# Attention sums on ScalarE, query deviations on VectorE, and the second routing in two parts, in a fused attention and mixture-of-experts kernel

## The chip, the cores and the metric

The kernel runs on one core of one Trainium2 chip. The metric is the device time of one execution in microseconds. A core has a matmul engine (TensorE, PE in the rows), a vector engine (VectorE, DVE), an engine for functions of one input (ScalarE, ACT), a general engine (GpSimd, POOL) and a queue engine (SyncE, SP). Each works through its own list of instructions in order. They wait for one another by semaphores: `wait_ge(sem, n)` holds an engine until others have raised `sem` to `n`.

## The reference

The model has 1,024 tokens (4 batches of 256) of 256 columns, and a context of the same shape. Four blocks follow each other, each added to `x`:

```python
x = x + fp8_matmul(layernorm(x), ctx)                    # block 1
x = x + moe(layernorm(x), E=32, K=4) + shared            # block 2
x = x + gamma * attention(layernorm(x), ctx, ctx, 8 heads)  # block 3
x = x + moe(layernorm(x), E=8, K=2) + shared             # block 4
...
qk = jnp.einsum('bhdq,bhdl->bhql', qh, kh) * scale       # attention, heads along the tokens
sm = jax.nn.softmax(qk, axis=-1)
ret = jnp.einsum('bhql,bhdl->bhdq', sm, vh)
```

In a mixture block a router gives every token logits over the experts; the K largest are kept, the token goes through these K small gated networks, and their outputs are summed with weights. A shared network, which every token goes through, is added.

## The kernel before, in words

Tokens lie in 8 tiles of 128. Every engine has one straight program, so the order of the work is the order in which these programs are written, and semaphores tie them together. The kernel calls the first mixture block `L0` and the second `L1`.

**Routing** (`routing`, on TensorE and VectorE). TensorE turns the normalised rows (`turn_rows`), ScalarE copies them out (`router_copies`), TensorE multiplies them by the router (`logits`). VectorE, once all eight tiles' logits are there, finds the largest, their positions and a mask of chosen experts (`mask`); TensorE counts and sums the masks; VectorE works out at which slot each token stands, and builds one-hot rows; TensorE multiplies these into a table of tokens (`tokens`, `tab`). GpSimd then gathers the tokens of each expert tile by the table (`gathers`, L443), after its part of the shared steps.

**Shared steps** (`shared_steps` on TensorE, `early_shared` and `after_shared` on the others). The shared network is cut into steps of one half network and one tile: 8 for `L0`, 16 for `L1`. `n_early` steps go with GpSimd's help during the routing, `n_mid` steps follow the token matmuls, the rest of `L1` comes after the expert tiles.

**Expert tiles** (`tiles`): 48 for `L0`, 20 for `L1`, of two blocks of 64 tokens each.

**Return.** GpSimd gathers the results back (`gather_back`, L457), one gather for each tile and choice, with two under way in `L0` and three in `L1`. VectorE adds them with their weights (`combine`; `take(t)` is that for the four rows of tile `t` of `L0`).

**Attention.** 8 tiles of 4 heads, 32 heads in all. Per tile, VectorE's `queries` works out mean and deviation and normalises the queries with the scale folded in. TensorE's `scores` come for a pair of heads, VectorE takes each head's maximum (`head_max`, L907), ScalarE the exponentials (`softmax_exp`, L601); TensorE transposes them (`turn_p`, L1223), ScalarE copies them out (`pT_copy`, L608). TensorE's `values` (L1236) then multiplies a tile's four heads by the values and, against a matrix of ones (L1241), gives the sums of the exponentials, already spread over 32 rows a head. `tile_out` on VectorE takes the reciprocal of these 256 columns, multiplies and adds. In between, at heads written out in tables, VectorE does the takes (`between`), and GpSimd works out the deviations of five pairs of tiles (`by_pool`): of tiles 4, 5 and 6, 7 for the queries (`SCALE`), of 0 to 5 for the layernorm of block 4 (1.0). VectorE picks each result up three heads later. The layernorm of the last pair follows the last tile's output.

TensorE's list repeats for each pair `p` of heads:

```python
turn_p(2 * p); turn_p(2 * p + 1)
if p + 2 < nheads // 2:
    scores(p + 2)
if p >= 2 and p % 2 == 0:
    values(p // 2 - 1)
```

## Time and profile before

| | us |
|---|---|
| median of 3 runs | 468.29 (465.24 to 471.99) |
| profiled execution, time | 462.66 |
| profiled execution, span from first to last instruction | 460.9 |
| TensorE busy | 359.1 (78%) |
| VectorE busy | 286.1 (62%) |
| ScalarE busy | 193.2 (42%) |
| GpSimd busy | 156.1 (34%) |

Busy time is an average over stages that have different limits. What a stage waits for is read from the timeline (instructions in order of time, with the idle time before each and what ended it) and from the table of stretches, which gives each engine's busy time and TensorE's granted clock. A granted clock of 1.00 is 2.4 GHz and 0.50 is 1.2 GHz. Matmuls are pipelined, so a busy TensorE is not one at its peak.

### The profile page before, as it was taken

To read this page: it belongs to the slowest core of one execution; us is meant where nothing else is said; L and a number is where in the kernel's file an instruction comes from. 1 tells how busy PE (TensorE), PEld (TensorE's weight loads), DVE (VectorE), ACT (ScalarE), POOL (GpSimd) and SP (SyncE) were. 2 spreads that over 40 slices of the span, in tenths; PEclk is the share of its full clock that TensorE was granted. 3 is DMA by queue.
4 is the path that set the end of the run, shared out by engine and by line. 5 is a ranking of instruction groups with operands and counts; after the bars stand their busy time and mean duration, and the time that the engine had idled before them with its cause. 6 is when DMAs were issued, how large, how long until landed. Compare 5 with 4: busy or idle time off the path is not lost.

```text
span 460.9 us, 8192 instructions
## 1 busy us (share of the span) xinstructions
PE 359.1 (78%) x2335; PEld 201.3 (44%) x2335; DVE 286.1 (62%) x793; ACT 193.2 (42%) x401; POOL 156.1 (34%) x237
## 2 busy tenths in 40 slices
PE   0003296779999999999993767978787889999894
PEld 0002183534555555455552434545465545544462
DVE  3999828825555555555556877788868335555374
ACT  1301243354555555555531434556642155554421
POOL 2160202463333333333006664562122423330273
PEclk9999999999999999999997557979999599999998
DMA  8999980065223223335532230278102112331143
GB/s 250 357 313 270 349 226 0 1 193 174 92 93 93 93 91 93 93 92 143 167 116 74 86 88 28 70 206 256 35 21 72 46 48 92 92 93 58 58 148 104
DMA packets 33803, 57.31 MB, mean 124 GB/s; under 512 B 4241, under 2 KB 20497, under 8 KB 33761
## 3 DMA queue, kind: packets, MB, share of 16 engines
q1 hardware_dynamic: 26577, 40.48, 28.4%
q0 software_dynamic: 5568, 15.21, 12.2%
q10 hardware_dynamic: 1616, 1.11, 0.8%
q8 instruction: 21, 0.34, 0.3%
q14 instruction: 21, 0.17, 0.1%
HBM read 44.72 MB, written 12.06 MB: 123 GB/s over the span
## 4 chain that ended last, share of the span: by engine, by line
PE 56%; DVE 18%; DMA 12%; POOL 6%; issue 5%; ACT 3%; DVEq 0%; SPq 0%; POOLq 0%; ACTq 0%
PE bank L1136 19%; PE bank L1163 12%; DMA arena<-m_ys,back 8%; PE bank L1147 5%; POOL arena L457 3%; PE bank L1025 3%; PE bank L1127 3%; PE bank L1074 2%; PE bank L1211 2%; DMA xg<-m_xn,tab 2%; DMA x_sb<-x 1%; DVE arena L912 1%; DVE att_nm L907 1%; PE bank L1223 1%; PE bank L1036 1%
## 5 line engine op out<-in xcount | busy, mean ns | idle before, releaser
L1136 PE MATMUL bank<-arena,xT 128*64 x272 | 111.2, 491 | 1.2 <-ACT xT L566 1.2
L1139 PE MATMUL bank<-xn,xT 128*64 128x384 f32 (+1 forms) x272 | 111.2, 491 | 0.0
L443 POOL DMA_INDIRECT xg<-m_xn,tab x68 | 65.4, 962 | 119.7 <-PE bank L1127 114.0
L1163 PE MATMUL bank<-arena,hT 96*64 (+1 forms) x272 | 70.3, 380 | 1.7 <-DVE hT L834 1.6
L1166 PE MATMUL bank<-xn,hT 96*64 96x256 f32 (+1 forms) x272 | 70.4, 380 | 0.0
L457 POOL DMA_INDIRECT arena<-m_ys,back x48 | 47.7, 994 | 64.2 <-DMA m_ys<-ysb 40.8
L559 ACT ACTIVATE xn<-arena 128x768 f32 (+1 forms) x68 | 56.2, 827 | 22.0 <-issue 22.0
L859 DVE TENSOR_TENSOR hh<-sg,bank 128x192 f32<-128x192 f32 (+1 forms) x71 | 24.8, 350 | 61.4 <-ACT sg L582 61.4
L1163 PEld LDWEIGHTS bank<-arena,hT 96*64 96x64 f32 (+1 forms) x272 | 34.8, 135 | 38.1 <-issue 27.6
L566 ACT ACTIVATE xT<-bank 128x256 f32<-128x256 f32 x71 | 27.3, 384 | 45.1 <-PE bank L1127 44.9
L601 ACT ACTIVATE arena<-bank,att_nm 128x256 f32<-128x256 f32 x64 | 26.9, 479 | 44.3 <-DVE att_nm L907 44.3
L828 DVE COPY xn<-arena 96x512 f32 (+1 forms) x68 | 28.8, 423 | 23.4 <-issue 23.4
L1136 PEld LDWEIGHTS bank<-arena,xT 128*64 128x64 f32 x272 | 31.3, 136 | 23.1 <-issue 14.0
L846 DVE COPY ysb<-bank 128x256 f32<-128x256 f32 x68 | 28.9, 425 | 13.3 <-PE bank L1166 6.8
L582 ACT ACTIVATE sg<-bank 128x192 f32<-128x192 f32 (+1 forms) x71 | 23.2, 327 | 32.1 <-PE bank L1139 29.5
L1223 PE MATMUL bank<-ident,arena 128*128 128x128 f32 x128 | 23.2, 317 | 16.4 <-ACT arena L608 13.9
L1025 PE MATMUL bank<-arena 128*128 128x352 f32 (+1 forms) x84 | 35.6, 554 | 0.0
L1166 PEld LDWEIGHTS bank<-xn,hT 96*64 96x64 f32 (+1 forms) x272 | 34.8, 135 | 0.0
L1139 PEld LDWEIGHTS bank<-xn,xT 128*64 128x64 f32 x272 | 31.3, 136 | 0.0
L1147 PE MATMUL bank<-ident,hh 128*96 128x128 f32 (+1 forms) x142 | 29.8, 292 | 0.5 <-DVE hh L859 0.5
L834 DVE COPY hT<-bank 96x256 f32<-96x256 f32 (+1 forms) x71 | 29.4, 414 | 1.2 <-PE bank L1147 1.1
L1147 PEld LDWEIGHTS bank<-ident,hh 128*96 128x96 f32 (+1 forms) x142 | 12.3, 125 | 40.8 <-issue 37.9
(166 smaller groups left out, 563.1 us busy)
## 6 DMA issues: line engine op xcount, KB each, us to landing
arena<-w_gu SPq DMA_DIRECT2D x3, 3456.0 KB, 15.1
m_ys<-ysb SPq DMA_DIRECT2D x68, 128.0 KB, 1.7
...
xg<-m_xn,tab POOLq DMA_INDIRECT x68, 2.9
```

The costliest lines, as they stand in the source:

```text
L443: nc.gpsimd.indirect_dma_start(out=xg[:, b, :], out_offset=None, in_=xn_d[L.name], in_offset=bass.IndirectOffsetOnAxis(ap=d["tab"][:, s:s ...
L457: nc.gpsimd.indirect_dma_start(out=back_rows[L.name][:, t, k, :], out_offset=None, in_=ys_d[L.name], in_offset=bass.IndirectOffsetOnAxis(a ...
L559: nc.scalar.activation(second[L.name][0][:, s % 2, :], arena[:, bass.ds(off, L.gu)], ACT.Copy).then_inc(m["gu_second"], 1)
L828: V.tensor_copy(second[L.name][1], arena[0:L.J, bass.ds(off + L.gu, 2 * H)]).then_inc(m["dn_second"], 1)
L834: V.tensor_copy(hT[0:L.J, s % 2].rearrange("p a m -> p (a m)"), bank[4 + s % 2][0:L.J, 0:2 * P]).then_inc(m["hT_copied"], 1)
L846: V.tensor_copy(ysb[:, s % BUFS, :], bank[6 + s % 2][:, 0:H]).then_inc(m["y_copied"], 1)
L1025: ins = T.matmul(bank[4 + n % 2][:, 0:2 * J2], RS[L.name]["xT"][:, t, c, :], arena[:, at:at + 2 * J2], start=(c == 0), stop=(c == C - 1))
L1136: T.matmul(bank[2 + s % 2][0:BLOCK, 0:2 * J2], xT[:, s % 2, c, 0:BLOCK], arena[:, bass.ds(off + c * 2 * J2, 2 * J2)], start=(c == 0), stop ...
L1139: return T.matmul(bank[2 + s % 2][BLOCK:P, 0:2 * J2], xT[:, s % 2, c, BLOCK:P], gu2[:, s % 2, cols], start=(c == 0), stop=(c == C - 1), ti ...
L1147: ins = T.transpose(bank[4 + s % 2][0:L.J, a * P:(a + 1) * P], hh[:, s % 2, a * L.J:(a + 1) * L.J], ident[:])
L1163: T.matmul(bank[6 + s % 2][0:BLOCK, 0:H], hT[0:L.J, s % 2, a, 0:BLOCK], arena[0:L.J, bass.ds(off + L.gu + a * H, H)], start=(a == 0), stop ...
L1166: ins = T.matmul(bank[6 + s % 2][BLOCK:P, 0:H], hT[0:L.J, s % 2, a, BLOCK:P], dn2[:, a * H:(a + 1) * H], start=(a == 0), stop=(a == 1), ti ...
```

## The change

It touches four places.

1. **Both routings** make the choice in two parts: `L0` the first four tiles and then the others, `L1` the first six and then two. The later tiles' logits go to another bank.
2. **Attention.** Each exponential also sums its row (`accum_out`). VectorE takes the reciprocal of a tile's 8 columns of sums (`head_inverses`), TensorE spreads them over rows by a matmul with the identity at the start of `values`, and `tile_out` multiplies by the result, in two passes. All query deviations run on VectorE, the normalising on ScalarE. The takes stand at heads 3 to 19 (`takes`), pairs of queries at heads 4, 12 and 19 (`by_pair`), GpSimd keeps three deviations, at heads 22, 24 and 28. The last two layernorms of block 4 are made one at a time.
3. **Shared steps of `L1`**: 1 early and 1 in the middle, instead of 4 and 3, so that 14 instead of 9 come after the expert tiles.
4. **Two gathers under way** in both returns, and no deviation between the gathers of `L0`.

```diff
+    L0.known, L1.known = NT // 2, NT - 2
...
-        rows_back = [sem(f"rows_back{i}") for i in range(3)]
-        under_way = {"m0": 2, "m1": 3}
+        rows_back = [sem(f"rows_back{i}") for i in range(2)]
 
         def returned(L, t, k):
 
-            j, n = t * L.K + k, under_way[L.name]
-            earlier = NT * L0.K // 2 if L is L1 and j % n < 2 else 0
-            return rows_back[j % n], 16 * (earlier + j // n + 1)
+            j = t * L.K + k + (NT * L0.K if L is L1 else 0)
+            return rows_back[j % 2], 16 * (j // 2 + 1)
...
-        n_early = {"m0": 4, "m1": 4}
-        n_mid = {"m0": 1, "m1": 3}
+        n_early = {"m0": 4, "m1": 1}
+        n_mid = {"m0": 1, "m1": 1}
...
-        by_pool = {5: ((4, 5), SCALE), 12: ((0, 1), 1.0), 14: ((6, 7), SCALE), 20: ((2, 3), 1.0), 28: ((4, 5), 1.0)}
+
+        by_pair = {4: (2, 3), 12: (4, 5), 19: (6, 7)}
+        by_pool = {22: (0, 1), 24: (2, 3), 28: (4, 5)}
...
-            gather_back(L0, (5, lambda: deviations(0)))
-            for i in range(1, len(by_pool)):
+            gather_back(L0)
+            for i in range(len(by_pool)):
                 deviations(i)
...
-                                         bias=nm[:, g % 4, q:q + 1]).then_inc(p_raw, 1)
+                                         bias=nm[:, g % 4, q:q + 1],
+                                         accum_out=sum_sb[:, t % 2, q, h:h + 1]).then_inc(p_raw, 1)
...
+            def queries(n, tiles):
+                act.wait_ge(chain_ready, n)
+                for t in tiles:
+                    normalise(t, q_ready)
...
+                if g in by_pair:
+                    queries(3 + sorted(by_pair).index(g), by_pair[g])
...
+                cut = L.known
+                for a, b, held in ((0, cut, bank[2]), (cut, NT, bank[3])):
+                    n, lg = b - a, held[:, 0:NT * E].rearrange("p (t e) -> p t e", t=NT)
+                    dve.wait_ge(m["logits"], b)
...
+            def head_inverses(t):
+                dve.wait_ge(p_raw, 2 * HPT * (t + 1))
+                if t >= 2:
+                    dve.wait_ge(av_done, t - 1)
+                V.reciprocal(inv_sb[:, t % 2], sum_sb[:, t % 2]).then_inc(inv_ready, 1)
+
             def tile_out(t):
                 dve.wait_ge(av_done, t + 1)
-                V.reciprocal(inv_sb, bank[6 + t % 2][:, H:2 * H]).then_inc(inv_ready, 1)
-                dve.wait_ge(inv_ready, t + 1)
-                V.scalar_tensor_tensor(out=att_sb, in0=bank[6 + t % 2][:, 0:H], scalar=gamma_sb[:], in1=inv_sb,
-                                       op0=ALU.mult, op1=ALU.mult).then_inc(att_ready, 1)
+                V.tensor_scalar(att_sb, bank[6 + t % 2][:, 0:H], gamma_sb[:], None, ALU.mult).then_inc(att_raw, 1)
+                dve.wait_ge(att_raw, t + 1)
+                V.tensor_tensor(att_sb, att_sb, bank[6 + t % 2][:, H:2 * H], ALU.mult).then_inc(att_ready, 1)
                 dve.wait_ge(att_ready, t + 1)
...
-            def queries(tiles, deviations=False):
-
-                if not deviations:
-                    link(statistics(tiles))
-                    inverse_deviation(V, link, tiles, SCALE)
-                normalise(tiles, q_ready)
+            def queries(tiles):
+
+                link(statistics(tiles))
+                inverse_deviation(V, link, tiles, SCALE)
+                negated_means(tiles[0], tiles[-1] + 1, chain_ready)
...
-            between = {0: lambda: take(2), 1: lambda: take(3), 2: lambda: queries([2, 3]), 4: lambda: take(4),
-                       5: lambda: take(5), 12: lambda: take(6), 14: lambda: take(7)}
+            takes = {3: 2, 4: 3, 9: 4, 12: 5, 16: 6, 19: 7}
             for g in range(nheads):
-                if g in between:
-                    between[g]()
+                if g in takes:
+                    take(takes[g])
+                if g in by_pair:
+                    queries(by_pair[g])
                 if g in by_pool:
-                    statistics(by_pool[g][0]).then_inc(stats_ready, 1)
+                    statistics(by_pool[g]).then_inc(stats_ready, 1)
                 if g - 3 in by_pool:
-                    group_tiles, scale = by_pool[g - 3]
-
                     dve.wait_ge(rstd_ready, sum(k <= g - 3 for k in by_pool))
-                    if scale == SCALE:
-                        queries(group_tiles, True)
-                    else:
-                        normalise(group_tiles, M["m1"]["xn_ready"])
+                    normalise(by_pool[g - 3], M["m1"]["xn_ready"])
                 if g + 4 < nheads:
                     head_max(g + 4)
+                if g % HPT == HPT - 1:
+                    head_inverses(g // HPT)
                 if g % HPT == 2 and g > HPT:
                     t = g // HPT - 1
                     tile_out(t)
                     dve.wait_ge(x3_ready, t + 1)
+            layernorm([NT - 2], last_ready)
             tile_out(NT - 1)
             dve.wait_ge(x3_ready, NT)
-            layernorm([NT - 2, NT - 1], M["m1"]["xn_ready"])
+            layernorm([NT - 1], last_ready)
...
-                        pe.wait_ge(att_ready, NT)
-                        shared_steps(L, "early", 0, n_early[L.name], 0, 2)
+                        shared_steps(L, "early", 0, n_early[L.name], 0, 1)
                         turn_rows(L, 3)
...
-                        o = bank[2][:, t * E:(t + 1) * E]
+                        o = bank[2 if t < L.known else 3][:, t * E:(t + 1) * E]
...
-                shared_steps(L, "early", 0, N, first, N + 1)
+                shared_steps(L, "early", 0, N, 1, N + 1)
+                begun = 0 if L is L0 else 1
+                shared_steps(L, "after", 0, n_mid[L.name], 0, begun)
                 for a in range(NT * K):
                     pe.wait_ge(m["onehots"], a + 1)
                     ins = T.matmul(bank[0][:, 0:L.tiles], r["pos1"][:, a, :], r["til1"][:, a, :], start=(a == 0),
                                    stop=(a == NT * K - 1))
                 ins.then_inc(m["tokens"], 1)
-                shared_steps(L, "after", 0, n_mid[L.name], 0, n_mid[L.name] + 1)
+                shared_steps(L, "after", 0, n_mid[L.name], begun, n_mid[L.name] + 1)
...
-                pe.wait_ge(pT_ready, HPT * (t + 1))
+                pe.wait_ge(inv_ready, t + 1)
                 if t >= 2:
                     pe.wait_ge(att_ready, t - 1)
+                for q in range(2):
+                    for h in range(HPT):
+                        T.matmul(bank[6 + t % 2][h * HEAD:(h + 1) * HEAD, H + q * P:H + (q + 1) * P],
+                                 inv_sb[:, t % 2, q, h:h + 1].broadcast_to([P, HEAD]), ident[:], start=True, stop=True,
+                                 tile_position=(0, h * HEAD))
+                pe.wait_ge(pT_ready, HPT * (t + 1))
                 for k in range(2):
                     for h in range(HPT):
                         rows = slice(h * HEAD, (h + 1) * HEAD)
                         at = (t % 2) * P + h * HEAD
-                        T.matmul(bank[6 + t % 2][rows, 0:H], vT[:, t // 2, k, at:at + HEAD], pT_sb[:, (HPT * t + h) % (2 * HPT), k, :],
+                        ins = T.matmul(bank[6 + t % 2][rows, 0:H], vT[:, t // 2, k, at:at + HEAD], pT_sb[:, (HPT * t + h) % (2 * HPT), k, :],
                                  start=(k == 0), stop=(k == 1), tile_position=(0, h * HEAD))
-                for k in range(2):
-                    for h in range(HPT):
-                        rows = slice(h * HEAD, (h + 1) * HEAD)
-                        ins = T.matmul(bank[6 + t % 2][rows, H:2 * H], ones32[:, 0:HEAD], pT_sb[:, (HPT * t + h) % (2 * HPT), k, :],
-                                       start=(k == 0), stop=(k == 1), tile_position=(0, h * HEAD))
                 ins.then_inc(av_done, 1)
```

Two places show how the order moves. First VectorE around the queries of tiles 2 and 3, in the attention. Before, L656 normalises the pair itself and two maxima (L907) of earlier heads stand between it and the first head of the pair; L875 are the sums of takes:

```order
L292 TENSOR_TENSOR nt<-nt,rstd 128x2
L294 SCALAR_TENSOR_TENSOR rstd<-nt,rstd 128x2
L656 TENSOR_SCALAR xn<-x_sb,mv,rstd 128x256 x2
L907 TENSOR_REDUCE att_nm<-bank 128x2 x2
L875 SCALAR_TENSOR_TENSOR x_sb<-arena,rw,x_sb 128x256 x4
L907 TENSOR_REDUCE att_nm<-bank 128x2
L875 SCALAR_TENSOR_TENSOR x_sb<-arena,rw,x_sb 128x256 x4
L648 BN_STATS st<-x_sb 128x6 x2
L651 BN_AGGR mv<-st 128x2 x2
```

```order
L297 TENSOR_TENSOR nt<-nt,rstd 128x2
L299 SCALAR_TENSOR_TENSOR rstd<-nt,rstd 128x2
L707 SCALAR_TENSOR_TENSOR nmr<-mv,rstd 128x2
L934 TENSOR_REDUCE att_nm<-bank 128x2 x3
L945 TENSOR_SCALAR arena<-bank,gamma_sb 128x256
L947 TENSOR_TENSOR arena<-arena,bank 128x256
L949 TENSOR_TENSOR x_sb<-x_sb,arena 128x256
L934 TENSOR_REDUCE att_nm<-bank 128x2
L941 RECIPROCAL arena<-arena 128x8
```

In the change L707 ends the chain, the normalising is gone from VectorE, and the three maxima (L934) that follow at once are of heads 8, 9 and 10, all of tile 2; the takes stand ahead of the chain.

Second TensorE in the second routing, from the count of tiles (the `cmp` row) to the first expert tile. L1014, L1025 and L1036 are a shared step's transposes, first and second matmuls, L1102 the token matmuls:

```order
L1097 MATMUL bank<-cmp,ones 1x40
L1014 MATMUL bank<-ident,hh 88x128 x2
L1025 MATMUL bank<-arena 128x352 x2
L1036 MATMUL bank<-arena,hT 128x256 x2
L1014 MATMUL bank<-ident,hh 88x128 x2
L1036 MATMUL bank<-arena,hT 128x256 x2
L1102 MATMUL bank<-arena 128x20 x16
L1025 MATMUL bank<-arena 128x352 x2
L1014 MATMUL bank<-ident,hh 88x128 x2
L1025 MATMUL bank<-arena 128x352 x2
L1036 MATMUL bank<-arena,hT 128x256 x2
L1014 MATMUL bank<-ident,hh 88x128 x2
```

```order
L1131 MATMUL bank<-cmp,ones 1x40
L1044 MATMUL bank<-ident,hh 88x128 x2
L1066 MATMUL bank<-arena,hT 128x256 x2
L1055 MATMUL bank<-arena 128x352 x2
L1138 MATMUL bank<-arena 128x20 x16
L1044 MATMUL bank<-ident,hh 88x128 x2
L1066 MATMUL bank<-arena,hT 128x256 x2
L1163 MATMUL bank<-ident,xg 128x128 x2
```

In the change one step's second half stands there (L1044, L1066), the middle step's first matmuls (L1055) come ahead of the token matmuls (L1138), and after those only its second half is left before the first tile's transposes (L1163).

## Rows read from the trace of the kernel before

**Rows 1.** Stretches: bounds, length; busy time (count) by engine; PEclk, DMA share, GB/s.

```profile
247.00:277.30 30.30, 16.53 (x84) 10.65 (x88) 24.23 (x75) 9.31 (x22) 18.89 (x20) 0.52 0.31 87
277.30:331.10 53.80, 44.21 (x396) 25.99 (x388) 42.15 (x78) 29.68 (x69) 22.16 (x66) 0.89 0.45 126
357.00:367.00 10.00, 8.29 (x30) 4.84 (x29) 3.69 (x19) 1.40 (x4) 4.64 (x5) 0.53 0.19 52
```

**Rows 2.** Timeline, first routing: start, length, instruction, idle before it.

```profile
58.32 3.60 PE L1074 MATMUL bank<-rw,arena 128*128 128x32 f32 x16
...
67.17 0.42 DVE L738 TENSOR_TENSOR lg<-bank,rb 128x256 f32<-128x256 f32 x1 [8.87 <-PE bank L1074]
...
71.42 1.90 DVE L752 TENSOR_REDUCE m<-arena 128x256 bf16<-128x1024 f32 x1
```

**Rows 3.** Groups by shape: busy us, mean ns of one, idle before.

```profile
L601 ACT ACTIVATE arena<-bank,att_nm 128x256 f32<-128x256 f32 x64 | 26.9, 479 | 44.3 <-DVE att_nm L907 44.3
...
L912 DVE RECIPROCAL arena<-bank 128x256 f32<-128x256 f32 x8 | 14.0, 1745 | 0.0
...
L488 ACT ACTIVATE xn<-x_sb,nmr,rstd 128x256 f32<-128x256 f32 x16 | 8.2, 588 | 19.8 <-DVE nmr L684 11.5 <-POOL nmr L415 8.4
...
L656 DVE TENSOR_SCALAR xn<-x_sb,mv,rstd 128x256 f32<-128x256 f32 x16 | 6.0, 411 | 2.3 <-POOLq L467 2.0
```

**Rows 4.** Timeline, VectorE, queries of tiles 2 and 3.

```profile
269.29 0.74 DVE L648 BATCH_NORM_STATS2 st<-x_sb 128x6 f32<-128x256 f32 x2
...
272.78 0.73 DVE L656 TENSOR_SCALAR xn<-x_sb,mv,rstd 128x256 f32<-128x256 f32 x2
```

**Rows 5.** Timeline, TensorE in the attention.

```profile
273.29 2.08 PE L1211 MATMUL bank<-arena,xn 32*128 32x256 f32 x8 [1.33 <-issue]
...
285.06 0.63 PE L1223 MATMUL bank<-ident,arena 128*128 128x128 f32 x4 [3.32 <-ACT arena L608]
...
293.38 1.13 PE L1211 MATMUL bank<-arena,xn 32*128 32x256 f32 x8
294.45 1.07 PE L1236 MATMUL bank<-arena 128*32 128x256 f32 x16
```

**Rows 6.** Timeline, VectorE at the end of the attention.

```profile
336.44 0.73 DVE L656 TENSOR_SCALAR xn<-x_sb,mv,rstd 128x256 f32<-128x256 f32 x2 [1.64 <-POOLq L467]
```

**Rows 7.** Timeline, second routing up to the first expert tile.

```profile
346.86 0.22 DVE L740 COPY lg<-bank 128x64 f32<-128x64 f32 x1 [2.78 <-PE bank L1074]
...
349.87 0.29 DVE L752 TENSOR_REDUCE m<-arena 128x64 bf16<-128x128 f32 x1
...
359.87 0.18 DVE L797 CAST tab<-bank 128x20 uint32<-128x20 f32 x1
...
360.81 1.05 POOL L443 DMA_INDIRECT xg<-m_xn,tab  x1 [2.51 <-DVE tab L797]
...
372.93 0.51 PE L1136 MATMUL bank<-arena,xT 128*64 x1 [0.56 <-ACT xT L566]
```

**Rows 8.** Timeline, tail.

```profile
433.76 1.35 PE L1025 MATMUL bank<-arena 128*128 128x352 f32 x4
...
436.15 1.35 PE L1025 MATMUL bank<-arena 128*128 128x352 f32 x4
...
453.48 1.13 PE L1036 MATMUL bank<-arena,hT 88*128 88x256 f32 x4 [0.47 <-ACT hT L511]
...
456.91 0.48 DVE L875 SCALAR_TENSOR_TENSOR x_sb<-arena,rw,x_sb 128x256 f32<-128x256 f32 x1 [0.94 <-DMA arena<-m_ys,back]
```

**Rows 9.** Timeline, small VectorE instructions of the second routing and the tail.

```profile
350.93 0.07 DVE L762 DVE_READ_ACCUMULATOR junk<-thr,cnt 8x1 f32 x1
...
431.92 0.20 DVE L974 RECIPROCAL s<-s 128x8 f32<-128x8 f32 x1
```

**Rows 10.** Part 6 of the page: transfers, count, median us from issue to landing.

```profile
xg<-m_xn,tab POOLq DMA_INDIRECT x68, 2.9
...
arena<-m_ys,back POOLq DMA_INDIRECT x48, 2.8
```

92 lines of the change are left out of this document (54 added, 38 removed).

## The prediction

> **What bounds the kernel now.** I read the span stage by stage, then the engine that the others wait for in each stage. The loops over the expert tiles, in the two expert stages, are not touched. What moves is around them: the first routing, the attention, the second routing, and the tail after the last expert tile.
>
> In the attention VectorE is the busiest engine: 42.15 of 53.8 us in its main part, against 29.68 for ScalarE; so 11.65 us of idle time is left there [rows 1]. TensorE looks fuller (44.21) only because it runs part of the time at the lower of its two clock levels. The reader is to see in [rows 5] that a gap of 3.32 us while TensorE waited for ScalarE is one of many: 8 score matmul records take 2.08 us at 273.29 (1.2 GHz) and 1.13 us at 293.38 (2.4 GHz). In the second routing TensorE and VectorE take turns, and the first expert tile starts at 372.93 although its rows' gather was issued at 360.81 [rows 7]: between the two stand three shared-expert steps on TensorE. The tail is a race of two queues that end together: TensorE's last shared step ends at 453.48 + 1.13 = 454.61, VectorE's last sum, which waits for the last gather, at 456.91 + 0.48 = 457.39 [rows 8].
>
> **First routing, in halves.** VectorE waits 8.87 us for the logits of all eight tiles and then works from 67.17 to 71.42 + 1.90 = 73.32, 6.15 us [rows 2]. The first four tiles' logits are there at 58.32 + 3.60 = 61.92 [rows 2]; half of the work, 3.1 us, now fits into 61.9 to 67.2. The second half has the same number of instructions on half the columns, so the mask comes 2.9 us earlier (bounds: 2.0, if the fixed part of each instruction weighs, and 3.1). Behind it TensorE, ScalarE, GpSimd and the first gather follow each other step by step up to the first expert tile, and nothing of them is there earlier for another reason, so they move with the mask. I take **-2.9**.
>
> **Attention, VectorE's work.** Per token tile the reciprocal over 256 columns (1.745 us) becomes one over 8 columns (0.20 [rows 9]) and one more pass over 256 columns, of about 0.41 like the normalising [rows 3]: -1.14 a tile, for the six tiles whose output falls into the main part -6.8. The query deviations of tiles 4, 5 and 6, 7 come from GpSimd to VectorE: a pair's statistics and chain take 272.78 - 269.29 = 3.5 us [rows 4], 3.7 with the negated means, where VectorE now pays the statistics, about 1.0, and the normalising, 0.73 [rows 4]; +2.0 a pair, +4.0. One take more lies in this part (four sums of 0.48 [rows 8], +2.0), because takes 4 to 7 stand at heads 9 to 19. So 42.15 becomes about 41.3: nothing is gained there.
>
> **Attention, what VectorE waits for.** Now the order counts. At heads 4, 12 and 19 VectorE takes, computes a query pair, and the next maximum but at most one is of a head of that pair. ScalarE's normalise (0.588 [rows 3]), TensorE's scores, the values, two transposes and the next scores all stand behind that chain on their queues. TensorE has by then been empty for 6 us or so (take 2.0 + pair 3.7), more than the 3.32 us gap after which the values and transposes ran at 1.2 GHz. At that level the way from the end of the chain to the second pair's maximum is 0.6 + scores 2.1 + values and broadcasts 2.8 + two transposes 2.4 + 1.0 for the first head of the next scores = 8.9 us (score and value records of [rows 5], those at 2.4 GHz doubled); VectorE has two maxima, 1.4 us, to fill it with. That is 7.5 us idle, three times, less 1.9 at the third where statistics and a small reciprocal fill: 20.6. At 2.4 GHz it is 0.6 + 4.15 - 1.4 = 3.3 each, 8 in all. In the table of before the query chains ran on GpSimd eight heads ahead, and VectorE's 11.65 us were mostly waits for gathers. I take 17, nearer to the slow end because of the clock column (0.52 and 0.53 in two stretches where TensorE had idled, though 0.89 over the main part [rows 1]): 41.3 + 17 - 53.8 = +4.5. The main part also starts some 1.0 late, since the takes no longer fill the first waits.
>
> The end of the attention loses a little too. VectorE waits 1.64 us for GpSimd's last chain, until 336.44 [rows 6]; that wait stays, and the small reciprocal of the last tile, for which TensorE's last values wait, now stands behind it. After it come two single-tile layernorms of about 3.3 us (a pair's 3.5 + 0.73, less one tile's statistics and normalising) in place of one for the pair, and two shorter outputs: +1.0. Attention in all **+6.5** (bounds -2, with 8 us idle, and +11, with 20.6 and ends that slip by 1 more).
>
> Here a rule of the Trainium skill speaks against the change. The row says that the same normalising takes 411 ns on VectorE and 588 ns on ScalarE [rows 3]. The page "ScalarE: Activation LUTs" (Rules for kernel authors) says to put additions and multiplications on VectorE rather than ScalarE. By that rule the five chains before scores would each be 0.18 us shorter if they had stayed, 0.9 us in all; the row agrees in direction.
>
> **Sums by ScalarE.** The trace has no exponential with an accumulated sum. The only accumulator it shows costs VectorE a second record of 0.07 us [rows 9]. 64 exponentials might cost nothing; at most each loses its overlap with the next and takes its full 0.479 plus 0.07 instead of 26.9 / 64 = 0.42 [rows 3], 0.13 more; of the 64 only those on the chain count, about 24, so 3 us. A gain is excluded, since the exponential itself stays. I take **+1**, nearest to the 0.07. TensorE's ones matmuls become broadcasts of half the columns, about -0.5 a tile, which is in the 2.8 above.
>
> **Second routing.** The last layernorm ends at 346.86 - 2.78 = 344.08; mask at 349.87 + 0.29 = 350.16, table at 359.87 + 0.18 = 360.05, gather at 360.81, first tile at 372.93, which is 28.85 after the layernorm [rows 7]. Now six tiles' choice (6/8 of 3.3, 2.5) is made while the last pair's logits come (2.8), and about 1.3 follows: mask at +4.1 instead of +6.1. From mask to table it was 9.9 us with GpSimd's shared steps stretching VectorE's small passes; with one step in place of four I take 9.0. Gather +0.8, landing 2.9 [rows 10], turn and copy 0.9: first tile at 4.1 + 9.0 + 0.8 + 2.9 + 0.9 = 17.7. TensorE's one middle step is over by then, its first half having moved ahead of the token matmuls. That is **-11.1** (bounds -8, if the step still ends last, and -12).
>
> TensorE comes to the first tile without the long run that brought its clock back: before, it was at 0.53 from 357 to 367 [rows 1] and the middle steps paid for it. Half of some 6 us of matmul time is now paid by the tiles: **+3** (0 to 3.5).
>
> **Tail.** Of 16 shared steps 5 fewer are done before the tiles, so 14 instead of 9 come after. A step takes 436.15 - 433.76 = 2.39 us of TensorE with no gap [rows 8]. The last ends at 454.61 + 5 x 2.39 = 466.6; an add and two sums make 468.0, against 457.39: **+10.6**. Two gathers under way instead of three cost nothing here: sixteen of 2.8 us [rows 10], two at a time, are some 23 us, and the 14 steps over them are 33. Were that cover gone, the slower gathers would end some 2 us later than now.
>
> **The sum.** -2.9 + 6.5 + 1 - 11.1 + 3 + 10.6 = +7.1. The profiled execution took 462.66 us (span 460.9), so 469.8 there; the median of the three runs shown is 468.29, 5.6 above it, and on that scale I forecast **475.4 us**, +1.5%. A measurement of this kernel tells 2%, 9.4 us, from no change.
>
> **Rivals.**
> 1. *TensorE keeps 2.4 GHz and the waits close* (chance 0.22). For it: the clock is back at 1.00 for most of the span, and the waits that go were 11.65 us. Then the attention is at -1 to -2 and the cold start at +1: 466. Against it: [rows 5]. The page "TensorE: Matmul & The Clock Gate" (Part 1) would side with it: it puts the penalty of ramping below 1% of a kernel's span, 4.6 us here. The trace disagrees so far: the first 30 us of the attention alone stand at 0.52 [rows 1].
> 2. *Slower by over 2%: ScalarE becomes the link* (0.20). If the sums cost 0.13 each and the normalises queue in front of transposed copies, all three gaps reach 7.5 us: attention +11, sums +3, the rest as above: 468.3 - 2.9 + 11 + 3 - 11.1 + 3 + 10.6 = 482. It decides from about 0.1 us per exponential.
> 3. *The moved steps are hidden* (0.08). If TensorE's steps in the tail overlapped the last expert tiles, or the second routing saved 13, with rival 1's attention: about 457. Against it: the tail's steps follow each other without a gap, so five more cannot hide.
>
> **How the numbers follow.** My forecast has 0.50, with its own range 470 to 481. The range 463 to 485 takes in most of rivals 1 and 2 and leaves out rival 3 and the ends. Faster by over 2% (under 458.9): rival 3 and a corner of 1, 0.08. Slower by over 2% (over 477.7): rival 2 and a third of the forecast, 0.37. Within: 0.55.
>
> **What would show it.** In the profile after: the first mask 3 us earlier; three TensorE gaps of 6 us before score matmuls, with 1.2 GHz behind them; an attention about 6 us longer from first take to last layernorm; 17 to 18 us from there to the first tile; 14 tail steps of 2.39 us, with VectorE's last sums waiting for TensorE and not for a gather. I am wrong if VectorE's waits in the attention stay under 12 us, if the exponential's record shows a costly companion, or if the tail's steps get shorter.

## The result, and the profile after

The kernel after takes 473.65 us (median of 26 executions, 469.32 to 477.01) against 469.30 (26 executions, 465.10 to 471.99) before: ratio 1.0101, 95% interval 1.0073 to 1.0128. That is 4.35 us or 0.9% slower, less than the 2% that tells a change from none, though the interval leaves no change out. The forecast was 475.4, +1.5%.

The profiled execution took 475.37 us (span 473.6), 12.7 more than the one before. By the medians only 4.35 of that is the change's: the profiled execution before lies 6.6 under its median, the one after 1.7 above. Both kernels scatter with TensorE's granted clock: one execution of the kernel before spans 460.0 us at a mean clock of 0.933, another 470.1 at 0.904; of the kernel after one spans 467.6 at 0.920, another 473.9 at 0.891. So I compare by medians against the kernel before on the same chip in the same session (+4.35 for the kernel after), and take from a profile only stages. Ratios leave out executions over 1.5% above their kernel's fastest, which with this scatter can shift a ratio by half a per cent against the medians.

The stages of the profiled executions, cut from the timelines at the first expert tile's first matmul, the first take, the end of the last layernorm, the first expert tile of `L1`, the first shared step behind the tiles and VectorE's last sum:

| kernel | to first tile | tiles `L0` | attention | second routing | tiles `L1` | tail | span |
|---|---|---|---|---|---|---|---|
| before | 97.31 | 149.81 | 96.96 | 28.85 | 58.29 | 26.17 | 460.9 |
| after | 94.33 | 151.41 | 106.32 | 19.45 | 60.41 | 39.58 | 473.6 |
| difference | -2.98 | +1.60 | +9.36 | -9.40 | +2.12 | +13.41 | +12.7 |

(The other -1.4 lies between VectorE's last sum and the end: 3.5 before, 2.1 after.)

TensorE's timeline after, at the places of [rows 5, 7, 8]; the number in brackets is the idle time ahead and what ended it:

```profile
275.51 2.07 PE L1247 MATMUL bank<-arena,xn 32*128 32x256 f32 x8 [7.69 <-issue]
277.51 1.08 PE L1270 MATMUL bank<-ident,arena 128*32 128x128 f32 x16
278.37 1.93 PE L1278 MATMUL bank<-arena 128*32 128x256 f32 x16
280.23 1.89 PE L1259 MATMUL bank<-ident,arena 128*128 128x128 f32 x8
282.05 1.13 PE L1247 MATMUL bank<-arena,xn 32*128 32x256 f32 x8
...
298.63 2.07 PE L1247 MATMUL bank<-arena,xn 32*128 32x256 f32 x8 [7.04 <-issue]
...
321.43 2.08 PE L1247 MATMUL bank<-arena,xn 32*128 32x256 f32 x8 [5.58 <-issue]
...
371.51 0.84 PE L1172 MATMUL bank<-arena,xT 128*64 x1 [0.55 <-ACT xT L575]
...
431.92 2.59 PE L1055 MATMUL bank<-arena 128*128 128x352 f32 x4
435.36 0.66 PE L1044 MATMUL bank<-ident,hh 128*88 128x128 f32 x2 [0.85 <-DVE hh L834]
435.80 2.56 PE L1055 MATMUL bank<-arena 128*128 128x352 f32 x4
...
468.87 1.13 PE L1066 MATMUL bank<-arena,hT 88*128 88x256 f32 x4 [0.47 <-ACT hT L520]
```

Three gaps of 5.6 to 7.7 us stand before the score matmuls of tiles 2, 4 and 6. Scores, broadcasts (L1270), values (L1278) and transposes behind the first run at 1.2 GHz; the next scores are back at 1.13. The first expert tile of `L1` and the tail's first steps start at 1.2 GHz too (0.84 for 0.51 in [rows 7]; 2.59 for 1.35 in [rows 8]).

VectorE after, against [rows 2, 6, 7, 8]:

```profile
70.35 1.03 DVE L779 TENSOR_REDUCE m<-arena 128x128 bf16<-128x512 f32 x1
...
277.59 1.29 DVE L934 TENSOR_REDUCE att_nm<-bank 128x2 f32<-128x512 f32 x2 [2.81 <-PE bank L1247]
283.21 0.69 DVE L934 TENSOR_REDUCE att_nm<-bank 128x2 f32<-128x512 f32 x1 [4.33 <-PE bank L1247]
...
300.71 1.29 DVE L934 TENSOR_REDUCE att_nm<-bank 128x2 f32<-128x512 f32 x2 [2.81 <-PE bank L1247]
306.67 0.69 DVE L934 TENSOR_REDUCE att_nm<-bank 128x2 f32<-128x512 f32 x1 [4.67 <-PE bank L1247]
...
323.51 1.29 DVE L934 TENSOR_REDUCE att_nm<-bank 128x2 f32<-128x512 f32 x2 [2.09 <-PE bank L1247]
328.38 0.69 DVE L934 TENSOR_REDUCE att_nm<-bank 128x2 f32<-128x512 f32 x1 [2.64 <-PE bank L1247]
...
343.58 0.73 DVE L679 TENSOR_SCALAR xn<-x_sb,mv,rstd 128x256 f32<-128x256 f32 x2 [2.19 <-POOLq L476]
...
351.65 0.41 DVE L679 TENSOR_SCALAR xn<-x_sb,mv,rstd 128x256 f32<-128x256 f32 x1
...
357.15 0.19 DVE L779 TENSOR_REDUCE m<-arena 128x16 bf16<-128x32 f32 x1
...
470.04 0.42 DVE L839 TENSOR_TENSOR x_sb<-x_sb,bank 128x256 f32<-128x256 f32 x1 [0.48 <-PE bank L1066]
470.49 1.01 DVE L902 SCALAR_TENSOR_TENSOR x_sb<-arena,rw,x_sb 128x256 f32<-128x256 f32 x2
```

The first mask ends at 71.38 (73.32 before). Behind each of the three gaps the maxima (L934) wait twice for scores, 7.1, 7.5 and 4.7 us, 19.4 in all. The second mask comes 5.3 us behind the last layernorm (6.1 before). At the end VectorE waits for TensorE, no longer for a gather.

The whole attention as one stretch in the table of stretches, before and then after (bounds, length, busy time and count of TensorE, weight loads, VectorE, ScalarE, GpSimd, then TensorE's clock, DMA share, GB/s):

```profile
247.12:344.08 96.96, 70.58 (x561) 44.09 (x562) 76.98 (x180) 45.54 (x105) 44.42 (x100) 0.79 0.35 97
```

```profile
245.74:352.06 106.32, 65.65 (x552) 44.27 (x552) 70.54 (x219) 56.55 (x175) 36.69 (x71) 0.72 0.31 89
```

VectorE works 6.4 us less and takes 9.4 longer: the time in which it is not busy went from 20.0 to 35.8 us.

ScalarE's timeline after shows a companion of each exponential:

```profile
283.94 0.47 ACT L613 ACTIVATE arena<-bank,att_nm 128x256 f32<-128x256 f32 x1 [0.55 <-DVE att_nm L934]
284.31 0.19 ACT L613 ACTIVATION_READ_ACCUMULATOR arena<-bank,att_nm 128x1 f32 x1
284.40 0.46 ACT L613 ACTIVATE arena<-bank,att_nm 128x256 f32<-128x256 f32 x1
```

The read lasts 0.19, but the next exponential starts 0.09 behind its start: 0.09 is the price.

### The profile page after: what moved, and what is told of

Same layout as the page of the kernel before. It is cut to its first block, busy times and chain, and to the rows that moved or that the text cites. A ratio compares the mean times of both kernels' runs of the same rounds, so it can differ in the third digit from the quotient of the medians.

```text
span 473.6 us, 8284 instructions
## 1 busy us (share of the span) xinstructions
PE 362.9 (77%) x2335; PEld 205.9 (43%) x2335; DVE 282.8 (60%) x845; ACT 201.7 (43%) x467; POOL 143.3 (30%) x203
## 3 DMA queue, kind: packets, MB, share of 16 engines
q1 hardware_dynamic: 26577, 40.48, 27.8%
## 4 chain that ended last, share of the span: by engine, by line
PE 62%; DVE 21%; issue 8%; DMA 5%; ACT 2%; POOL 2%; DVEq 0%; ACTq 0%; SPq 0%; POOLq 0%
PE bank L1172 20%; PE bank L1199 12%; PE bank L1183 5%; PE bank L1055 4%; PE bank L1163 3%; PE bank L1247 3%; PE bank L1259 3%; PE bank L1066 3%; DMA arena<-m_ys,back 2%; DVE arena L816 2%; PE bank L1106 2%; DMA x_sb<-x 2%; DVE att_nm L934 1%; PE bank L1278 1%; PE bank L1044 1%
## 5 line engine op out<-in xcount | busy, mean ns | idle before, releaser
L1172 PE MATMUL bank<-arena,xT 128*64 x272 | 114.5, 504 | 1.2 <-ACT xT L575 1.2
L1175 PE MATMUL bank<-xn,xT 128*64 128x384 f32 (+1 forms) x272 | 114.4, 504 | 0.0
L468 POOL DMA_INDIRECT arena<-m_ys,back x48 | 46.6, 971 | 70.8 <-DMA m_ys<-ysb 41.3
L1247 PE MATMUL bank<-arena,xn 32*128 32x256 f32 x128 | 23.0, 521 | 28.6 <-issue 21.4
L1172 PEld LDWEIGHTS bank<-arena,xT 128*64 128x64 f32 x272 | 32.3, 140 | 24.3 <-issue 15.2
L934 DVE TENSOR_REDUCE att_nm<-bank 128x2 f32<-128x512 f32 x32 | 21.3, 685 | 25.8 <-PE bank L1247 25.5
L613 ACT ACTIVATE arena<-bank,att_nm 128x256 f32<-128x256 f32 x64 | 29.8, 474 | 15.2 <-DVE att_nm L934 15.1
L1055 PE MATMUL bank<-arena 128*128 128x352 f32 (+1 forms) x84 | 36.0, 560 | 0.0
L1175 PEld LDWEIGHTS bank<-xn,xT 128*64 128x64 f32 x272 | 32.3, 140 | 0.0
L497 ACT ACTIVATE xn<-x_sb,nmr,rstd 128x256 f32<-128x256 f32 x24 | 12.6, 589 | 44.6 <-DVE nmr L707 36.2
```

Of the source, the lines that this page charges most:

```text
L468: nc.gpsimd.indirect_dma_start(out=back_rows[L.name][:, t, k, :], out_offset=None, in_=ys_d[L.name], in_offset=bass.IndirectOffsetOnAxis(a ...
L613: nc.scalar.activation(pr_sb[:, g % 4, q, :], bank[g % 4][:, q * H:(q + 1) * H], ACT.Exp, bias=nm[:, g % 4, q:q + 1], accum_out=sum_sb[:, ...
L1055: ins = T.matmul(bank[4 + n % 2][:, 0:2 * J2], RS[L.name]["xT"][:, t, c, :], arena[:, at:at + 2 * J2], start=(c == 0), stop=(c == C - 1))
L1172: T.matmul(bank[2 + s % 2][0:BLOCK, 0:2 * J2], xT[:, s % 2, c, 0:BLOCK], arena[:, bass.ds(off + c * 2 * J2, 2 * J2)], start=(c == 0), stop ...
L1175: return T.matmul(bank[2 + s % 2][BLOCK:P, 0:2 * J2], xT[:, s % 2, c, BLOCK:P], gu2[:, s % 2, cols], start=(c == 0), stop=(c == C - 1), ti ...
L1247: ins = T.matmul(bank[g % 4][:, q * H:(q + 1) * H], xn[rows, t, q * P:(q + 1) * P], k_sb[rows, t, :], start=True, stop=True, tile_position ...
```

## The experiments

The stages of all of them, as above, and the median less that of the kernel before in the same session:

| kernel | to first tile | tiles `L0` | attention | second routing | tiles `L1` | tail | median less before |
|---|---|---|---|---|---|---|---|
| after | 94.3 | 151.4 | 106.3 | 19.5 | 60.4 | 39.6 | +4.4 |
| chains_earlier | 94.9 | 150.1 | 98.5 | 19.4 | 60.4 | 39.6 | +2.2 |
| chains_on_pool | 95.4 | 151.0 | 96.6 | 19.4 | 59.6 | 36.8 | -3.9 |
| fill_gaps | 95.4 | 150.9 | 101.2 | 19.7 | 59.6 | 36.8 | +2.1 |
| no_sums | 96.3 | 152.0 | 104.2 | 18.6 | 59.6 | 36.8 | +4.3 |
| l0_whole | 97.7 | 150.5 | 105.5 | 18.6 | 59.3 | 37.2 | +6.1 |
| steps_back | 94.7 | 150.7 | 104.9 | 27.8 | 57.9 | 30.7 | +4.4 |
| steps_back3 | 94.6 | 150.2 | 105.6 | 27.6 | 57.9 | 25.9 | -1.1 |
| pool_steps3 | 94.9 | 150.6 | 96.6 | 26.2 | 57.8 | 25.9 | -9.1 |
| pool_fill | 94.0 | 150.9 | 101.6 | 27.6 | 57.8 | 25.9 | -5.5 |
| pool_g3 | 93.9 | 150.5 | 92.2 | 27.6 | 57.8 | 26.4 | -15.5 |
| pool_g3_later | 95.6 | 151.7 | 88.9 | 30.8 | 58.0 | 26.2 | -13.0 |
| before_g3 | 96.5 | 150.0 | 90.0 | 32.8 | 58.3 | 26.4 | -6.8 |

Each row of stages is one execution. Four kernels run the same attention (after, l0_whole, steps_back, steps_back3): 104.9 to 106.3, mean 105.6. pool_g3 and pool_g3_later run the same attention too and differ by 3.3; the eleven kernels that choose in two parts in the first routing reach the first tile at 93.9 to 96.3. So a stage is known to 1 to 3 us.

The medians come from 4 to 26 executions that scatter by up to 10 us, and a few us between two of them are not told apart. By the intervals of the ratios below, chains_on_pool, steps_back3 and the pool versions are faster than the kernel after (1.0073 to 1.0128); chains_earlier, fill_gaps, no_sums, l0_whole and steps_back overlap with it, and what is said of these five rests on their stages.

**My theory** was that the attention got longer because the query chains stand directly ahead of the heads that need them, so that TensorE runs empty; the rival, that ScalarE, with its sums and normalises, had become the link.

**chains_earlier**

```diff
-        by_pair = {4: (2, 3), 12: (4, 5), 19: (6, 7)}
+        by_pair = {3: (2, 3), 9: (4, 5), 16: (6, 7)}
...
-            takes = {3: 2, 4: 3, 9: 4, 12: 5, 16: 6, 19: 7}
+            takes = {1: 2, 3: 3, 6: 4, 8: 5, 12: 6, 15: 7}
```

> The kernel after with only the places changed: the query pairs at heads 3, 9 and 16 instead of 4, 12 and 19, and the takes moved ahead with them. The work on every engine is the same. Theory (the place starves TensorE): of the three gaps of TensorE (7.7, 7.0, 5.6 us in the profile after) the second and third shrink to under 3 us, the first by 1 us, VectorE's idle time in the attention falls from 25.8 us to about 17, and the time goes down by 5 us (3 to 9). Rival (ScalarE is the link: its exponentials with sums, its normalises and copies set the pace): the gaps move but the attention keeps its length, within 2 us of the kernel after.

Ratio 1.0044 (0.9990 to 1.0098). TensorE's timeline, at the scores of tiles 2, 4 and 6:

```profile
271.93 2.08 PE L1247 MATMUL bank<-arena,xn 32*128 32x256 f32 x8 [4.67 <-issue]
...
291.90 2.08 PE L1247 MATMUL bank<-arena,xn 32*128 32x256 f32 x8
...
312.81 2.08 PE L1247 MATMUL bank<-arena,xn 32*128 32x256 f32 x8
```

The first gap lost 3.0 us, the others are gone, and the attention is 7 us shorter with the same work on ScalarE and VectorE: by the stages, the place of chains and takes was the cause. VectorE's idle time ahead of the maxima, 25.8 us in the kernel after and 7.3 before, is 18.3 here; the 25.8 of the expectation is this time, not all of VectorE's idle time in the attention, which is 35.8. The median is only 2.2 lower, and the interval does not show even that. These scores still run at 1.2 GHz.

**chains_on_pool**

```diff
-        by_pair = {4: (2, 3), 12: (4, 5), 19: (6, 7)}
-        by_pool = {22: (0, 1), 24: (2, 3), 28: (4, 5)}
+        by_pair = {2: (2, 3)}
+        by_pool = {5: ((4, 5), SCALE), 12: ((0, 1), 1.0), 14: ((6, 7), SCALE), 20: ((2, 3), 1.0), 28: ((4, 5), 1.0)}
...
-            takes = {3: 2, 4: 3, 9: 4, 12: 5, 16: 6, 19: 7}
+            takes = {0: 2, 1: 3, 4: 4, 5: 5, 12: 6, 14: 7}
```

> The kernel after with the attention's order of the kernel before: takes at heads 0, 1, 4, 5, 12, 14, query chains of tiles 4, 5 and 6, 7 on GpSimd eight and seven heads ahead of their scores, normalised by VectorE; the sums stay on ScalarE, the two single layernorms, the routings and the tail stay too. Theory (the place): TensorE's gaps of over 5 us go, VectorE has 8 us of reciprocals less than in the kernel before, so the attention from first take to last layernorm is 94 us (90 to 98) against 97.0 before and 106.3 after, and the time is 10 us under the kernel after (7 to 15). Rival (ScalarE is the link): 64 exponentials at 0.09 us more keep it above 102 us, and the time is less than 5 us under the kernel after.

Ratio 0.9957 (0.9908 to 1.0007). 9 us of attention are gained against the mean of the four, and the whole is 8.3 us under the kernel after by the medians, 6.8 by the ratios. The sums stayed on ScalarE, so they were not the link. Place is not all that moved, though: two chains went to GpSimd and their normalising to VectorE. And 96.6 is only the 97.0 of the kernel before, with 9 us less work on VectorE (67.7 against 77.0). So something else held it.

**fill_gaps**

```diff
-                pe.wait_ge(q_ready, t + 1)
                 if p >= 2:
                     pe.wait_ge(p_raw, 4 * (p - 1))
+                for _ in range({0: 18, 4: 20, 8: 20, 12: 16}.get(p, 0)):
+                    T.matmul(bank[2 * p % 4][:, 0:P], ones32[:], ident[:], start=True, stop=True)
+                pe.wait_ge(q_ready, t + 1)
```

> The kernel after with matmuls of constants put into TensorE's four long gaps of the attention (7.2 us before the first scores, 7.7, 7.0 and 5.6 us before those of tiles 2, 4 and 6): 18, 20, 20 and 16 products of 128x128, which are 0.16 us each at 2.4 GHz and 0.32 at 1.2 GHz by the row of the transposes, so 2.6 to 6.4 us, under the gap. Their results are overwritten; no other work changes. Theory A (the clock that falls in a gap is part of the price): the clock in the 10 us behind each gap is over 0.8 instead of 0.5, the scores, values and transposes behind it take half, and the attention gets 5 us shorter (3 to 8). Theory B (the gap itself is the price, the chain of VectorE and ScalarE behind which TensorE stands empty): the attention keeps its length within 1.5 us, and so does the time.

Ratio 1.0120 (1.0073 to 1.0168). Stretches of 10 us around the first long gap and behind it, in the kernel after and then in fill_gaps (columns as above, TensorE's clock third from the end):

```profile
263.00:273.00 10.00, 4.82 (x21) 3.26 (x19) 6.87 (x19) 5.11 (x19) 6.48 (x7) 0.50 0.28 81
273.00:283.00 10.00, 7.49 (x56) 4.90 (x56) 2.75 (x12) 4.21 (x13) 5.15 (x6) 0.56 0.28 79
283.00:293.00 10.00, 7.08 (x74) 4.78 (x72) 8.96 (x20) 8.22 (x29) 5.36 (x6) 0.96 0.29 83
```

```profile
262.00:272.00 10.00, 10.00 (x50) 8.03 (x47) 6.17 (x13) 7.04 (x25) 6.72 (x7) 0.54 0.32 91
272.00:282.00 10.00, 8.02 (x75) 5.94 (x75) 4.56 (x19) 3.72 (x11) 4.88 (x7) 0.83 0.28 80
282.00:292.00 10.00, 8.49 (x90) 6.17 (x87) 8.46 (x18) 8.20 (x28) 5.91 (x7) 1.00 0.25 70
```

With no work taken away and matmuls added, the attention is 5.1 us under the kernel after's profile and 4.4 under the mean of the four. Theory A held in the stages: about half of what the attention had lost was the clock behind the gaps. The time does not confirm it: the median is 2.2 lower than that of the kernel after, within the scatter, and the ratio shows nothing of it.

**no_sums** leaves out the sums and the division by them (a constant 1 stands for them).

```diff
-                                         bias=nm[:, g % 4, q:q + 1],
-                                         accum_out=sum_sb[:, t % 2, q, h:h + 1]).then_inc(p_raw, 1)
+                                         bias=nm[:, g % 4, q:q + 1]).then_inc(p_raw, 1)
```

> The kernel after without the accumulated sums: the exponentials write no sum, and the division by the sums is left out (a constant 1 stands for them). Theory (the sums are cheap): ScalarE loses its 64 companion records, 5 to 6 us of its time, but only 24 exponentials or so stand on the chain, so the time falls by 1 to 3 us. Rival (ScalarE is the link): 5 us or more.

Ratio 1.0121 (1.0029 to 1.0212). ScalarE's busy time in the attention falls from 56.6 to 50.9 us, the attention by 1.4 from the mean of the four, the median by nothing. The sums cost 0 to 1.4 us; the rival's 5 does not show.

**l0_whole**

```diff
-    L0.known, L1.known = NT // 2, NT - 2
+    L0.known, L1.known = NT, NT - 2
```

> The kernel after with the first routing chosen in one part, as in the kernel before. By the prediction's own term the first tile and all behind it come 2.9 us later. By the profile after, where the first expert tiles ran at a granted clock of 0.83 and gave back 1.6 us of what the mask had gained, the time goes up by only 1 to 2 us. Rival (the half that is done early only waits elsewhere): no change.

Ratio 1.0169 (1.0099 to 1.0239). First tile 3.4 us later, tiles 0.9 shorter, median 1.7 higher: what the profile had let expect, but with six executions the two intervals allow 0 as well as the 2.9 of the prediction. The kernel after's stretch in which the first tiles ran slowly:

```profile
94.00:104.00 10.00, 8.74 (x44) 3.32 (x44) 3.58 (x12) 4.74 (x10) 4.78 (x5) 0.83 0.96 296
```

**steps_back and steps_back3**

```diff
-        n_early = {"m0": 4, "m1": 1}
-        n_mid = {"m0": 1, "m1": 1}
+        n_early = {"m0": 4, "m1": 4}
+        n_mid = {"m0": 1, "m1": 3}
```

with the early steps in TensorE's and ScalarE's lists where the kernel before has them; and, in steps_back3, three under way for `L1` alone:

```diff
-        rows_back = [sem(f"rows_back{i}") for i in range(2)]
+        rows_back = [sem(f"rows_back{i}") for i in range(3)]
+        under_way = {"m0": 2, "m1": 3}
...
-                        if t * L.K + k >= 2:
+                        if t * L.K + k >= under_way[L.name]:
```

> The kernel after with four early and three middle shared steps in the second routing, as in the kernel before, instead of one and one; choice in two parts kept. Theory (what the second routing gains the tail gives back): layernorm to first tile 25 to 28 us instead of 19.5, the tiles 1 to 2 us shorter, the tail 26 us instead of 39.5; in all 5 us less than the kernel after (2 to 8), because the steps moved into the tail cost there more than they freed. Rival (the routing's gain is real and the tail's extra lies under the gathers): no less than the kernel after, up to 4 us more.

> The kernel steps_back (four early and three middle steps) with three gathers under way in the tail instead of two, as in the kernel before. In steps_back TensorE's last step ended at 461.97 and VectorE's last sum, which waited for the last gathers, at 466.67, a tail of 30.7 us. Theory (the longer tail was the cover of the two gathers): the tail falls to 26.2, the time by 4 us (3 to 5) to about 468. Rival (the gathers share one bound whatever their number): the tail keeps 30 us.

Ratios 1.0132 (1.0036 to 1.0228) and 0.9993 (0.9957 to 1.0030). VectorE's last sums, first in steps_back, then in steps_back3:

```profile
462.88 0.48 DVE L902 SCALAR_TENSOR_TENSOR x_sb<-arena,rw,x_sb 128x256 f32<-128x256 f32 x1 [1.91 <-DMA arena<-m_ys,back]
...
466.19 0.48 DVE L902 SCALAR_TENSOR_TENSOR x_sb<-arena,rw,x_sb 128x256 f32<-128x256 f32 x1 [1.49 <-DMA arena<-m_ys,back]
```

```profile
460.12 0.48 DVE L904 SCALAR_TENSOR_TENSOR x_sb<-arena,rw,x_sb 128x256 f32<-128x256 f32 x1 [0.35 <-DMA arena<-m_ys,back]
461.32 0.48 DVE L904 SCALAR_TENSOR_TENSOR x_sb<-arena,rw,x_sb 128x256 f32<-128x256 f32 x1 [0.71 <-DMA arena<-m_ys,back]
```

Putting the steps back alone gained nothing, so that expectation failed, and the rival's number came: with nine steps in the tail, two gathers at a time end last, 4.85 us later than three. With three, the whole is 5.5 us under the kernel after by the medians, 5.1 by the ratios. From layernorm to the last sum steps_back3 takes 111.4 us, the kernel after 119.4 (116.7 with the 36.8 of the faster tails), before 113.3: moving the steps cost more in tail and tiles than it freed. The choice in two parts without the moved steps is worth about 1 us there (27.6 and 27.8 for 28.85; before_g3 below has 32.8).

**pool_steps3, pool_g3, before_g3.** pool_steps3 is chains_on_pool with steps_back3's edits; pool_g3 has three gathers under way in the attention too; before_g3 is the kernel before with that alone. The edit, shown against the kernel after:

```diff
-            return rows_back[j % 2], 16 * (j // 2 + 1)
+            return rows_back[j % 3], 16 * (j // 3 + 1)
...
-                        if t * L.K + k >= 2:
+                        if L is L1 or t * L.K + k >= 3:
```

> A version meant to beat both: the attention's order of chains_on_pool, the steps of steps_back, three gathers under way in the tail, and of the change the choice in two parts and the sums on ScalarE. By stages: attention 96.6 as in chains_on_pool, layernorm to first tile 27.8, tiles 57.9, tail 26.2: 5 us under chains_on_pool (3 to 8), near 459 us. If the attention and the second routing are tied by something else than the order, such as the clock, it gains less than 2.

> pool_steps3 with three gathers under way in the attention too, where the kernels before and after have two (a gather starts every 1.55 us there; GpSimd's own issue takes 0.96 + 0.30, so at best every 1.26). Theory C: take 3 ends up to 4 us earlier, TensorE's gap of 6.2 us before the turn of head 5 falls to about 3, and the attention from 96.6 to 93 (91 to 95). Theory A: the attention falls by less than 1.5 us, as TensorE still stands at 1.2 GHz. It could also get longer, if three transfers at a time slow the loads of the next weights that run beside them.

> The kernel before with one thing changed: three gathers under way in the attention instead of two. It tells whether pool_g3's gain (attention 92.2 against 97.0) needs the change's sums on ScalarE. If VectorE's work is the bound once the gathers are out of the way, the 8 us of reciprocals that this kernel still has hold it at 95 us or more and the time falls by 2 us or less. If the gathers alone were the bound, the attention falls to 93 and the time by 4 us.

Ratios 0.9790 (0.9717 to 0.9862), 0.9731 (0.9656 to 0.9807) and 0.9866 (0.9809 to 0.9923). GpSimd's timeline, first of pool_steps3, then of pool_g3:

```profile
246.61 1.16 POOL L470 DMA_INDIRECT arena<-m_ys,back  x1 [0.82 <-DMA arena<-m_ys,back]
248.07 0.96 POOL L470 DMA_INDIRECT arena<-m_ys,back  x1 [0.30 <-issue]
249.85 0.95 POOL L470 DMA_INDIRECT arena<-m_ys,back  x1 [0.83 <-DMA arena<-m_ys,back]
```

```profile
245.94 0.96 POOL L468 DMA_INDIRECT arena<-m_ys,back  x1 [0.30 <-issue]
247.21 0.96 POOL L468 DMA_INDIRECT arena<-m_ys,back  x1 [0.30 <-issue]
248.47 0.96 POOL L468 DMA_INDIRECT arena<-m_ys,back  x1 [0.30 <-issue]
```

With two under way a gather waits for an earlier one to land; with three only GpSimd's issue is left, one each 1.26 us. The attention falls by 4.4 in pool_g3, and by 7 in before_g3, where I had expected VectorE's reciprocals to hold it: that expectation failed in my theory's half. The landing of the gathers had bounded the attention of the kernel before, and once it is lifted, sums on VectorE (90.0) and on ScalarE (92.2 and, in pool_g3_later, 88.9) do equally well. pool_g3 beats both kernels, against before by 15.5 us by the medians and 2.7% (1.9 to 3.4) by the ratio.

One stage of before_g3 got longer though its code is that of the kernel before: the second routing, 32.8 us for 28.85. VectorE waits there 6.87 us for logits, where [rows 7] has 2.78, because TensorE does the shared steps ahead of them at 1.2 GHz. First before_g3, then the kernel before:

```profile
337.69 2.55 PE L1023 MATMUL bank<-arena 128*128 128x352 f32 x4
343.41 0.22 DVE L738 COPY lg<-bank 128x64 f32<-128x64 f32 x1 [6.87 <-PE bank L1072]
```

```profile
342.43 1.35 PE L1025 MATMUL bank<-arena 128*128 128x352 f32 x4
```

The profile of before_g3 lies at its median, that of the kernel before 6.6 under its own. So the 28.85 may be a lucky stage; with one profile of that kernel this is not shown.

**pool_fill** is pool_steps3 with the 18 fillers of fill_gaps ahead of the first scores, and 16 in `turn_p`, behind its wait for the copies:

```diff
+                for _ in range({5: 16}.get(g, 0)):
+                    T.matmul(bank[4 + g % 2][:, 0:P], ones32[:], ident[:], start=True, stop=True)
```

> pool_steps3 with matmuls of constants in TensorE's two longest gaps of the attention's first half: 18 before the first scores (7.1 us empty) and 16 before the turn of head 5 (6.2 us empty); 0.16 us each at 2.4 GHz, 0.32 at 1.2. Theory A (the attention did not follow VectorE's saved 8 us because TensorE ran its first 35 us at 1.2 GHz): the clock there rises to 0.75 and the attention falls from 96.6 to 93 (91 to 95). Theory C (the gathers that land one by one set the pace up to the fourth take, whatever the clock): the takes that wait for a gather stay where they are and the attention falls by less than 1.5 us.

Ratio 0.9925 (0.9877 to 0.9973), attention 5 us longer. The fillers of head 5 stood behind a wait that itself ended late:

```profile
272.78 5.35 PE L1262 MATMUL bank<-ident,ones 128*128 128x128 f32 x32 [6.59 <-ACT arena L625]
```

They came after the gap, on the chain, and at 1.2 GHz up to 276 us. Theory A was thus not tried fairly there. The fillers ahead of the first scores raised the clock from 245 to 255 us to 0.85 (0.55 in pool_steps3), but take 3's last wait for a gather still ended at 266.40 (266.44), as Theory C has it.

**pool_g3_later**, against pool_g3:

```diff
-                        pe.wait_ge(att_ready, NT)
-                        shared_steps(L, "early", 0, n_early[L.name], 0, 2)
+                        shared_steps(L, "early", 0, n_early[L.name], 0, 1)
                         turn_rows(L, 3)
...
+                    pe.wait_ge(att_ready, NT)
+                    shared_steps(L, "early", 0, N, 1, 2)
...
-                shared_steps(L, "early", 0, N, first, N + 1)
+                shared_steps(L, "early", 0, N, 1 if L is L0 else 2, N + 1)
```

> pool_g3 with the early shared steps placed later in the second routing, their number (four and three) unchanged: half a step before the last two tiles' rows are turned, one behind their logits, the rest before the token matmuls. In pool_g3 VectorE waits 5.0 us for the last logits, with two steps in front of them on TensorE. If the order of TensorE's queue is what holds the choice, the mask comes 3 us earlier and the first tile 2 us (0 to 4), the tail as it is. If it is the sum of TensorE's work there, the steps only wait elsewhere and the first tile does not move.

Ratio 0.9703 (0.9649 to 0.9758). The mask came 2.8 us earlier behind the layernorm (6.2 for 9.0), the first tile not at all (30.8 for 27.6): the steps waited elsewhere, ahead of the token matmuls, for which VectorE now waits 4.11 us. The clock has a part in it that was not separated: TensorE stands at 1.2 GHz there up to 352 us, in pool_g3 up to 341.

## Why the prediction held, step by step

**First routing, -2.9.** The first tile came 3.0 us earlier, but that is partly luck. The mask came 1.9 earlier: its logits began 0.6 later in this execution, and from the last logits to the mask it took 3.59 us, not 3.1. The other 1.1 were gained between mask and first tile, where I had put nothing. Over the eleven profiles that choose in two parts and the three that do not (before, before_g3, l0_whole) the first tile comes 2.3 earlier (94.9 for 97.2). What the step left out was in the tiles: the first ran at a clock of 0.83, and they gave 1.6 back, 0.8 over all these profiles. I had counted that for `L1` only.

**Attention, +6.5, and sums, +1.** Together +9.4 in the profile, +8.6 against the mean of the four. The mechanism was as written: three gaps of about 6 us (7.7, 7.0, 5.6), 1.2 GHz behind them, VectorE waiting for the scores. The size that was off is that of these waits. The slow end had 7.5, 7.5 and 5.6, 20.6 in all, and the rows show 7.1, 7.5 and 4.7, 19.4; I took 17, for part of the way at 2.4 GHz. Two more waits, 1.61 and 2.71 us, stand ahead of the first maxima, where I had 1.0. VectorE's work was nearly right: over the whole attention my terms make -5.1 (1.14 less for each of eight tiles, 4.0 more for two chains), and it fell by 6.4.

One reason that I gave does not stand in the rows: the transposes directly behind the gap of 3.32 us took 0.63 for four, which is 2.4 GHz [rows 5]. Only the scores and values behind them ran slower, as here in the kernel before:

```profile
287.30 1.93 PE L1236 MATMUL bank<-arena 128*32 128x256 f32 x16
```

Nor were VectorE's 11.65 us of idle time before mostly waits for gathers: of the rows with a wait in that stretch, gathers have 3.1 us and scores 7.1. The gathers set the pace all the same, as before_g3 shows.

The page "ScalarE: Activation LUTs" (Rules for kernel authors) of the Trainium skill spoke for keeping the normalising on VectorE. The trace agrees on the sign (589 ns against 409); chains_earlier left it on ScalarE and its attention still shrank, so it decided little.

**Sums on ScalarE.** Forecast +1 within 0 to 3: no_sums gives 0 to 1.4. The price of one is 0.09, near the 0.07 of [rows 9]. Rival 2, by which ScalarE would become the link from about 0.1 each, was close in the price and in the length of two of the gaps; its 3 us for the sums did not come.

**Second routing, -11.1.** Measured -9.4: the mask came 5.3 us after the layernorm instead of 4.1, since TensorE, at 1.2 GHz, had the last two tiles' logits late (VectorE waits 1.36 us ahead of the second part); the other 0.5 lies behind the mask. Cold start of the tiles, +3: +2.1.

**Tail, +10.6.** Six profiles have fourteen steps in the tail: four show 36.8 to 37.2, and two, the kernel after among them, 39.6. Less 26.2 that is +10.6 to +11.0, and 2.75 more where the clock fell at the tail's start. The step's size was right, the clock's part was not in it. TensorE, not a gather, ended last, as forecast. That the two gathers cost nothing held under the longer tail; the price without that cover was 4.85 (steps_back), not my 2.

**The sum.** +7.1 was forecast; the profiles differ by 12.7, the medians by 4.35. Of the profiles' 5.6 over the forecast, the first routing with its tiles has 1.5, the attention with the sums 1.9, the second routing 1.7, the tail with the end 1.4, and the tiles of `L1` give 0.9 back. So the total came nearer than the stages did, and that is luck: the profiles' sum was 5.6 too small, the medians' 2.75 too large. In which stages the profile before got its 6.6 us under the median was not traced; before_g3 points to the second routing. In the table of stages the change looks slower than it is by about as much.

**Rival 1** (TensorE keeps 2.4 GHz) fell: the clock over the attention went from 0.79 to 0.72. The page "TensorE: Matmul & The Clock Gate" (Part 1) of the Trainium skill puts the ramp penalty, where it tells of a kernel's warm-up, under 1% of a typical span. Here fill_gaps' 4.4 us of attention, the 2.75 of the tail and the 1.6 of the first tiles are 8.8, 1.9% of the span by the stages, so the trace does not agree for a kernel whose clock falls again and again. **Rival 3** fell with the tail.

**What stays open.** With three gathers, 9 us less work on VectorE buys nothing in the attention (90.0 for 92.2 and 88.9). TensorE's clock there (0.73 to 0.77) and the chain through ScalarE (54 us busy against 45) are both possible; no run separates them. Which parts of the change make pool_g3 faster than before_g3 was not tried either: of 5.8 us between their profiles the second routing has 5.2, with the clock's part in it, and the first routing with its tiles 2.2, the tiles of `L1` have 0.5, and the attention gives 2.2 back.
